# Two layers, the first a routed tree: fifth-level choices by pairs of tiles, and seven zero products ahead of TensorE's work

## What was changed

`choose5` handles two tiles in one call, so that each small operation covers twice the columns; 4 times the parent number plus the base row is worked out once a group (`bases5`), and one subtraction gives the row numbers. The level-4 activations of all four tiles of a group are kept, as are the row numbers of level 5. Tiles 0 and 1 are chosen after the dots of tile 2, tiles 2 and 3 where tile 2 alone was; the call for tile 3 at the head of the next iteration is gone. ScalarE's gelu of tile 3's level-4 picks goes ahead of the level-5 work of tile 0, with the scaling of its rows left where it was. GpSimd issues the gather of tile 1 directly behind that of tile 0. At the start VectorE sets a 128x512 tile to zero, and TensorE multiplies it by itself seven times before it waits for its first input; the products are overwritten.

```diff
@@ -198,11 +198,12 @@
         rel4 = sb("l0_rel4", [P, 2, GT * TREES])
         mx, mw = sb("l0_mx", [P, GT * TREES]), sb("l0_mw", [P, GT * TREES])
         t1, t2 = sb("l0_t1", [P, GT * PICK]), sb("l0_t2", [P, GT * PICK])
-        rel5 = sb("l0_rel5", [P, TREES])
-        idx = {4: sb("l0_idx4", [P, 2, GT * TREES], U32), 5: sb("l0_idx5", [P, SLOTS, TREES], U32)}
+        base45 = sb("l0_base45", [P, 2, GT * TREES])
+        idx = {4: sb("l0_idx4", [P, 2, GT * TREES], U32), 5: sb("l0_idx5", [P, GT, TREES], U32)}
         rows = {4: m["wide"][:].rearrange("p (s t x) -> p s t x", s=SLOTS, t=TREES), 5: sb("l0_rows5", [P, SLOTS, TREES, ROW])}
         pick = {L: sb(f"l0_pick{L}", [P, 2, PICK]) for L in (4, 5)}
-        actv = {L: sb(f"l0_act{L}", [P, 2, PICK]) for L in (4, 5)}
+        actv = {4: sb("l0_act4", [P, GT, PICK]), 5: sb("l0_act5", [P, 2, PICK])}
+        act_of = lambda L, r: actv[L][:, r % (GT if L == 4 else 2), :]
         ftop = sb("l0_ftop", [P, 2, GT, D])
         halfb = sb("l0_halfb", [P, 4])
         gi, gz, gf, c = (sb("l0_" + k, [P, GW]) for k in ("gi", "gz", "gf", "c"))
@@ -224,6 +225,7 @@
 
         x_in = [st(f"x_in{g}", 16) for g in range(NG)]
         early, middle, late = ctx.semaphore("early_in"), ctx.semaphore("middle_in"), ctx.semaphore("late_in")
+        filled = st("warm_operand_filled")
         consts, halved, padded = st("l0_consts"), st("bias_halved"), st("pad_zeroed")
         xn_ready, x_turned, xT_ready = st("xn_ready"), st("x_turned"), st("xT_ready")
         log_full, log_kept, weighed = st("log_full"), st("log_kept"), st("top_weighed")
@@ -333,8 +335,8 @@
                     pool.wait_ge(idx4_ready.sem, idx4_ready.after(r // GT))
                     at = idx[4][:, r // GT % 2, r % GT * TREES:(r % GT + 1) * TREES]
                 else:
-                    pool.wait_ge(idx5_ready.sem, idx5_ready.after(r))
-                    at = idx[5][:, r % SLOTS, :]
+                    pool.wait_ge(idx5_ready.sem, idx5_ready.after(r // 2))
+                    at = idx[5][:, r % GT, :]
                 if r >= SLOTS:
                     pool.wait_ge(spread[L].sem, spread[L].after(r - SLOTS))
                 for p in range(TREES):
@@ -349,11 +351,9 @@
                 if on(g - 1):
                     gather(4, GT * (g - 1) + 3)
                     gather(5, GT * (g - 1) + 0)
+                    gather(5, GT * (g - 1) + 1)
                 if on(g):
                     gather(4, GT * (g) + 0)
-                if on(g - 1):
-                    gather(5, GT * (g - 1) + 1)
-                if on(g):
                     gather(4, GT * (g) + 1)
                 if on(g - 1):
                     gather(5, GT * (g - 1) + 2)
@@ -503,6 +503,12 @@
                     pe.wait_ge(z_kept.sem, z_kept.after(h - NZ))
                 pe.matmul(z_ps[h % NZ][0:2 * NH, :], m["Wab"], m["xT_pad"][:, h * SG:(h + 1) * SG, TAPS - 1:], start=True, stop=True).then_inc(z_full.sem, 1)
 
+            def rehearse(n):
+                for _ in range(n):
+                    pe.matmul(acc[0][:].rearrange("p j d -> p (j d)"), t_[:, 0, :], t_[:].rearrange("p j d -> p (j d)"), start=True, stop=True, skip_group_check=True)
+
+            pe.wait_ge(filled.sem, 1)
+            rehearse(7)
             pe.wait_ge(early, 16 * len(EARLY0))
             pe.wait_ge(consts.sem, 1)
             for g in range(NG + 5):
@@ -650,13 +656,19 @@
                 act.activation(AT[0:wd, slot_of(k), :], log_ps[n % 2][0:wd, :], ACT.Gelu, bias=w["top_bias"][0:wd, k:k + 1]).then_inc(log_kept.sem, 1)
 
             def gelu(L, r):
+                gelu_picks(L, r)
+                scale_rows(L, r)
+
+            def gelu_picks(L, r):
                 act.wait_ge(pick_ready[L].sem, pick_ready[L].after(r))
-                act.activation(actv[L][:, r % 2, :], pick[L][:, r % 2, :], ACT.Gelu).then_inc(act_ready[L].sem, 1)
+                act.activation(act_of(L, r), pick[L][:, r % 2, :], ACT.Gelu).then_inc(act_ready[L].sem, 1)
+
+            def scale_rows(L, r):
                 act.wait_ge(act_ready[L].sem, act_ready[L].after(r))
                 for k in range(PICK):
                     p, f = k // FAN, k % FAN
                     z = rows[L][:, r % SLOTS, p, (FAN + f) * D:(FAN + f + 1) * D]
-                    ins = act.activation(z, z, ACT.Copy, scale=actv[L][:, r % 2, k:k + 1])
+                    ins = act.activation(z, z, ACT.Copy, scale=act_of(L, r)[:, k:k + 1])
                     if k % 4 == 3:
                         ins.then_inc(scaled[L].sem, 1)
 
@@ -700,8 +712,9 @@
             act.wait_ge(middle, 16 * len(MIDDLE0))
             for g in range(NG + 4):
                 if on(g - 3):
+                    gelu_picks(4, GT * (g - 3) + 3)
                     gelu(5, GT * (g - 3) + 0)
-                    gelu(4, GT * (g - 3) + 3)
+                    scale_rows(4, GT * (g - 3) + 3)
                 if on(g - 1):
                     gelu_top(g - 1, 2)
                 if on(g - 2):
@@ -762,6 +775,7 @@
         @block.vector
         def _(dve):
             ch = Chain(ctx, nc, dve, "l0_dve", 0)
+            dve.memset(t_[:], 0.0).then_inc(filled.sem, 1)
             four = lambda ap: ap.rearrange("p (a f) -> p a f", f=FAN)
 
             def dots(L, r):
@@ -817,12 +831,14 @@
                 else:
                     dve.tensor_tensor(idx[4][:, h % 2, :], out, w["base4"][:], ALU.add).then_inc(idx4_ready.sem, 1)
 
-            def choose5(r):
-                dve.wait_ge(act_ready[4].sem, act_ready[4].after(r))
-                moves(actv[4][:, r % 2, :].rearrange("p (j t f) -> p j t f", j=1, f=FAN), 1, mx[:, 0:TREES], t1[:, 0:PICK], t2[:, 0:PICK], mw[:, 0:TREES])
-                at = rel4[:, r // GT % 2, r % GT * TREES:(r % GT + 1) * TREES]
-                ch.link(dve.scalar_tensor_tensor(rel5[:], at, float(FAN), mw[:, 0:TREES], ALU.mult, ALU.subtract))
-                dve.tensor_tensor(idx[5][:, r % SLOTS, :], rel5[:], w["base5"][:], ALU.add).then_inc(idx5_ready.sem, 1)
+            def bases5(h):
+                ch.mark(dve.scalar_tensor_tensor(base45[:, h % 2, :], rel4[:, h % 2, :], float(FAN), w["base5"][:], ALU.mult, ALU.add))
+
+            def choose5(h, q):
+                dve.wait_ge(act_ready[4].sem, act_ready[4].after(GT * h + 2 * q + 1))
+                n = 2 * TREES
+                moves(actv[4][:, 2 * q:2 * q + 2, :].rearrange("p j (t f) -> p j t f", f=FAN), 2, mx[:, 0:n], t1[:, 0:2 * PICK], t2[:, 0:2 * PICK], mw[:, 0:n])
+                dve.tensor_tensor(ids(idx[5][:, 2 * q:2 * q + 2, :]), base45[:, h % 2, n * q:n * (q + 1)], mw[:, 0:n], ALU.subtract).then_inc(idx5_ready.sem, 1)
 
             def scan(h):
                 dve.wait_ge(gate_kept.sem, gate_kept.after(h, 3))
@@ -886,8 +902,6 @@
                 dve.scalar_tensor_tensor(nmr[:, v], mv[:, v, 0], -1.0, rstd[:, v], ALU.mult, ALU.mult).then_inc(scaling.sem, 1)
 
             for g in range(NG + 4):
-                if on(g - 4):
-                    choose5(GT * (g - 4) + 3)
                 if on(g - 2):
                     choose(g - 2, 2)
                 if on(g - 3):
@@ -900,8 +914,9 @@
                 if on(g - 4):
                     dots(5, GT * (g - 4) + 2)
                 if on(g - 3):
-                    choose5(GT * (g - 3) + 0)
+                    bases5(g - 3)
                     dots(4, GT * (g - 3) + 2)
+                    choose5(g - 3, 0)
                 if on(g - 4):
                     dots(5, GT * (g - 4) + 3)
                 if on(g - 3):
@@ -911,14 +926,13 @@
                 if on(g - 2):
                     choose(g - 2, 3)
                 if on(g - 3):
-                    choose5(GT * (g - 3) + 1)
                     dots(5, GT * (g - 3) + 0)
                 if g == NG + 3:
                     weigh_taps()
                 if on(g - 4):
                     raise_f(g - 4)
                 if on(g - 3):
-                    choose5(GT * (g - 3) + 2)
+                    choose5(g - 3, 1)
                 if on(g - 1):
                     choose(g - 1, 1)
                 if on(g) or on(g - 4):
@@ -2344,7 +2358,7 @@
     a["iota"] = np.broadcast_to(np.arange(FAN ** (TOP - 1), dtype=f)[None], (P, FAN ** (TOP - 1)))
     a["first"] = np.broadcast_to(np.tile(np.arange(FAN, 0, -1, dtype=f), TREES)[None], (P, PICK))
     a["base4"] = np.broadcast_to(np.tile(np.arange(TREES, dtype=f) * FAN ** 4 + OFF[4], GT)[None], (P, GT * TREES))
-    a["base5"] = np.broadcast_to(np.arange(TREES, dtype=f)[None] * FAN ** 5 + OFF[5], (P, TREES))
+    a["base5"] = np.broadcast_to(np.tile(np.arange(TREES, dtype=f) * FAN ** 5 + OFF[5], GT)[None], (P, GT * TREES))
     a["iota1"] = np.broadcast_to(np.tile(np.arange(FAN, dtype=f), FAN)[None], (P, PICK))
     a["pen"] = np.where(np.eye(P, dtype=bool), f(MASKED), f(0))
     half = np.arange(0, DH, 2, dtype=f)
@@ -2376,7 +2390,7 @@
 SHAPES0 = dict(
     cols=[P, NCOL], ident=[P, P], pen=[P, P], top_in=[P, TOPW], top_out=[P, 12, D + PICK], top_bias=[P, 12],
```

(2 more changed lines are left out.)

## What the kernel has to compute

```python
# 4 trees (P), fan-out 4, depth 5; G nodes a tree, 4 logits a node
act4 = gelu(x @ W_in.T + b_in).reshape(B, P, G, FAN)
decisions = argmax(act4, axis=-1)
current, nodes, platform = zeros((B, P)), [zeros((B, P))], 0
for d in range(DEPTH):
    moves = take_along_axis(decisions, current[..., None], axis=2)[..., 0]
    next_platform = platform + FAN ** d
    current = next_platform + FAN * (current - platform) + moves
    nodes.append(current)
    platform = next_platform
mask = sum(one_hot(n, G) for n in nodes)
new_logits = (act4 * mask[..., None]).reshape(B, HID) @ W_out.T
```

## Baseline

| what | value |
|---|---|
| median of 3 runs (lowest, highest) | 1480.02 us (1478.56, 1483.22) |
| profiled execution, its time and its span | 1478.64 us, 1476.8 us |
| first layer | about 0 to 565 us of the span |
| window 200 to 525 us: VectorE, ScalarE, TensorE busy | 298.16, 297.22, 265.76 us of 325 |
| 30 to 70 us: TensorE, VectorE busy | 37.39, 12.48 us of 40 |
| granted TensorE clock, 20 to 28 us, 28 to 34 us, 34 to 40 us | 0.50, 0.53, 1.00 |
| mean of one 128x512 logits instruction of TensorE at 34 to 70 us | 637 ns |

### Its profile

One profiled execution on the slowest core, in us unless ns is written; L12 is line 12 of the kernel. 1 busy time (PEld: TensorE's weight loads), 2 busy tenths in 40 slices (PEclk: granted clock), 3 DMA queues, 4 the chain that ended last, 5 costly groups with the idle time before them and its releaser, 6 DMA issues.

```text
span 1476.8 us, 31195 instructions
## 1 busy us (share of the span) xinstructions
PE 1277.1 (86%) x9400; PEld 878.2 (59%) x9400; DVE 1255.6 (85%) x4146; ACT 1222.5 (83%) x3366; POOL 915.2 (62%) x1443
## 2 busy tenths in 40 slices
PE   6998988889897677995799999999999999999986
PEld 3666666666566443442466666666666666666665
DVE  3288898988989983787799999999999999999985
ACT  2368998989989985784698998989989898998985
POOL 0246546464464530577887878778787777878753
PEclk8998999999999687996899999999999999999998
DMA  4269778696787972697010211102111011101243
GB/s 114 101 228 338 249 294 313 224 339 243 272 303 270 390 275 72 181 301 273 22 36 12 46 46 39 42 12 46 46 35 45 14 46 46 35 17 42 71 112 104
DMA packets 152103, 210.18 MB, mean 142 GB/s; under 512 B 68224, under 2 KB 105216, under 8 KB 151808
## 3 DMA queue, kind: packets, MB, share of 16 engines
q0 software_dynamic: 36864, 134.76, 25.0%
q1 hardware_dynamic: 113952, 70.80, 17.4%
q10 hardware_dynamic: 1120, 2.64, 0.5%
HBM read 168.84 MB, written 26.74 MB: 132 GB/s over the span
## 4 chain that ended last, share of the span: by engine, by line
PE 24%; ACT 18%; issue 9%; DVE 1%; POOL 1%; ACTq 0%; DVEq 0%; POOLq 0%
ACT lo_s_ps L1788 6%; PE lo_qk_ps L1483 4%; PE lo_s_ps L1546 4%; PE lo_h_ps L1594 4%; PE lo_o_ps L1584 3%; ACT L1877 3%; ACT lo_sq L1770 2%; PE lo_v_ps L1494 2%; ACT prepared_then_rounds L1848 2%; PE lo_s_ps L1533 1%; PE lo_h_ps L1606 1%; ACT prepared_then_rounds L1796 1%; PE lo_o_ps L1516 1%; PE lo_ft_ps L1566 1%; PE lo_o_ps L1566 1%
## 5 line engine op out<-in xcount | busy, mean ns | idle before, releaser
L341 POOL DMA_INDIRECT wide<-in_table,l_idx x128 | 128.6, 1005 | 194.5 <-DVE l_idx L818 130.5
L1788 ACT ACTIVATE lo_s_ps<-lo_s_ps,lo_nmx,lo_rn 128x128 f32<-128x128 f32 x504 | 219.4, 440 | 2.0 <-DVE lo_nmx L2102 1.6
L341 POOL DMA_INDIRECT l_rows<-in_table,l_idx x128 | 129.8, 1014 | 75.4 <-DVE l_idx L825 38.8
L659 ACT ACTIVATE l_rows<-l_rows,l_act 128x128 f32<-128x128 f32 x512 | 153.1, 387 | 1.0
L659 ACT ACTIVATE wide<-wide,l_act 128x128 f32<-128x128 f32 x512 | 153.1, 387 | 1.0
L776 DVE CUSTOM_DVE_ANT_0 wide<-wide,xn_tok 128x128 f32<-128x128 f32 x512 | 142.6, 346 | 5.3 <-DMA wide<-in_table,l_idx 5.3
L440 PE MATMUL l_S<-pre,l_AT 128*128 128x144 f32 (+3 forms) x832 | 127.5, 304 | 20.2 <-ACT l_AT L650 20.2
L440 PEld LDWEIGHTS l_S<-pre,l_AT 128*128 128x128 f32 (+2 forms) x832 | 114.8, 204 | 49.7 <-ACT l_AT L650 36.1
L776 DVE CUSTOM_DVE_ANT_0 l_rows<-l_rows,xn_tok 128x128 f32<-128x128 f32 x512 | 142.7, 346 | 1.1 <-DMA l_rows<-in_table,l_idx 1.1
L1977 POOL TENSOR_TENSOR lo_de_kS<-lo_de_S,lo_de_ops 128x384 f32<-128x384 f32 x128 | 135.3, 1057 | 10.0
L416 PE MATMUL l_log<-l_xT,top_in 128*128 128x512 f32 (+1 forms) x192 | 112.5, 678 | 18.9 <-ACT l_AT L650 18.1
(11 more groups left out here) (328 smaller groups left out, 3661.5 us busy)
## 6 DMA issues: line engine op xcount, KB each, us to landing
lo_VE<-lo_V SPq DMA_DIRECT2D x64, 128.0 KB, 2.4
scratch_ops<-prepared_then_rounds SPq DMA_DIRECT2D x4, 1792.0 KB, 7.0
lo_de_ops<-scratch_ops SPq DMA_DIRECT2D x16, 448.0 KB, 4.1
lo_de_qo<-scratch_qo SPq DMA_DIRECT2D x16, 256.0 KB, 4.5
scratch_qo<-prepared_then_rounds SPq DMA_DIRECT2D x7, 512.0 KB, 8.4
x_tok<-in_x SPq DMA_DIRECT2D x8, 256.0 KB, 5.5
wide<-in_table,l_idx POOLq DMA_INDIRECT x128, 6.0
l_rows<-in_table,l_idx POOLq DMA_INDIRECT x128, 6.2
```

The lines of the kernel that those rows point to most:

```text
L341: pool.indirect_dma_start(rows[L][:, r % SLOTS, p, :], None, a[f"table{L}"], bass.IndirectOffsetOnAxis(ap=at[:, p:p + 1], axis=0)).then_in ...
L659: ins = act.activation(z, z, ACT.Copy, scale=actv[L][:, r % 2, k:k + 1])
L1788: ins = act.activation(here, here, ACT.Exp, scale=rn[:, v % 2, j, 2 * k + e:2 * k + e + 1], bias=nmx[:, j, e, k:k + 1], accum_out=sums[:, ...
```

## A guess before measuring

The prediction took VectorE's work to be on the path, though not all of it, and TensorE to bound the fill. Gains of 10 us from choices, about 1 in the drain and 4 at the start made 15: 1465 us, between 1455 and 1475.

## Measured

The kernel needs nearly the same time, 0.42% less.

The changed kernel takes 1474.24 us (median of 5 runs, 1472.45 to 1475.84) against 1480.33 us (the kernel before, now a median of 5): a ratio of 0.9958, 95% interval 0.9946 to 0.997, or 4.4 to 8.0 us less. It is faster, but by 6 us where 15 were forecast. The profiled execution has a span of 1472.7 us against 1476.8.

A forecast was written before the change was run, and what follows sets the result against it.

The forecast's parts named there:

- half of VectorE's saved 21 us comes through, 10 us: First layer's groups: cheaper choices save VectorE 2.6 us a group, 21 us over eight; half was forecast to shorten the time.
- the way to lose the saving: At VectorE's wait for the last transposes: saved work only lengthens it; with 4 us lost at the start, 1483 us; slower 0.06.
- the start, net 4 us: Pipeline fill: seven zero products delay first transposes about 4 us, but work behind them loses about 8; net gain 4 us.
- the drain, about 1 us: Drain of the pipeline: tile 3's earlier gelu removes a stall, about 1 us, partly given back by the pair's later gather.
- the pair's later gathers: In the drain: gathering a pair later gives back some of the about 1 us from tile 3's earlier gelu.

## Review

### Why the prediction was right in direction and wrong in size

**Where the 6 us come from.** They come mainly from the drain of the first layer's pipeline, the last three of its eight groups. VectorE merges each finished group into x; from the fifth merge to the last the profile shows 136.8 us before and 133.2 after, 3.6 of the 4.1 us between the two spans. In the middle groups the change brought nothing on balance, 61.1 us a group before and 61.4 after. Two things cancel there: the new order of the calls shortens the period by 1.1 us, and falls of TensorE's granted clock, which came in every middle group of the changed kernel, take more than that.

The period is set by a loop: VectorE's merge and norms, ScalarE's rows that wait for the norms and its list up to its 64x512 gelu, TensorE's work from there to the last transposes of the group, and the merge that waits for them. Moving those transposes ahead of 17 transposing adds and one gate product took the period of the changed kernel to 58.1 us and its time from 0.9958 to 0.9908 of the time before. The amount of VectorE's work in the choices is not on this loop: doing the new choices' arg-max twice, or not at all, left the time where it was (1472.7 and 1474.5 us, beside 1474.2).

**Step: "half of VectorE's saved 21 us comes through, 10 us".** The saving itself was sized about right: a choice took 1.14 us before, four a group, and two pairs of about 1.05 us and one operation of 0.16 take their place, 2.3 us less a group, or 18 us. The share that comes through was wrong: in the middle groups none of the saved work does. VectorE and ScalarE were both busy for 91 to 92% of that stretch, and from this I took VectorE's work to be partly on the path. It became waiting for TensorE: between 150 and 430 us VectorE's waits for it went from 17.4 to 29.7 us, and the one at the merge, which was named as the way to lose the saving, from 13.4 to 20.6. Most of that growth at the merge is the clock's: a merge behind a fall of the clock waited 3.9 us in the kernel before and 4.0 to 4.2 in the changed one, a merge without one 2.2 to 2.6 in the kernel before.

What did help in the middle is the order, with which ScalarE hardly waits for VectorE's dots any more (6.8 us between 150 and 430 us before, none after). In middle periods without a costly fall of the clock the loop took 60.13 us in the kernel before. It took 59.05 us with the new order, whether the choices were doubled, left out, or done by the 12 old operations.

**What the order gained was given back to TensorE's clock.** From the start of ScalarE's rows of norms to the start of its 64x512 gelu the changed kernel took 44.4 us in each of the four middle periods, the kernel before 44.8 to 45.5. From there to the merge the changed kernel took 10.3 us in all five middle groups. The kernel before took 8.6 us in four and 10.3 in one. The clock makes the difference. Windows of the kernel before around one group (from, to, length; busy of TensorE, weight loads, VectorE, ScalarE, GpSimd; then the granted clock):

```profile
352.00:355.00 3.00, 3.00 (x23) 2.37 (x21) 2.94 (x12) 2.30 (x8) 2.39 (x3) 1.00 0.94 308
355.00:358.00 3.00, 3.00 (x22) 2.44 (x23) 2.25 (x11) 3.00 (x12) 2.39 (x3) 1.00 0.89 307
```

and of the changed kernel around the same group:

```profile
352.00:355.00 3.00, 3.00 (x17) 2.21 (x17) 1.89 (x10) 3.00 (x11) 2.39 (x3) 0.74 0.93 308
355.00:358.00 3.00, 3.00 (x19) 2.63 (x18) 0.34 (x1) 3.00 (x12) 1.98 (x3) 0.69 1.00 332
```

The clock falls to half for some 3.5 us just where TensorE is on the loop, and VectorE, with 0.34 us of work in the second window, waits. The one slow group of the kernel before, with its merge at 299.00 us, has the same fall: 0.60 from 294 to 297 us. This costs 1.65 us a group. Periods with another fall, some 13 us ahead of the gelu, were 0.7 us longer than those without; the changed kernel had it in all four periods, the kernel before in three. By these prices, as an estimate, the order gained 4.3 us over the four periods and the clock took 5.6 more than before, which makes the 1.3 us that the middle lost.

The fall between gelu and merge is not a fixed property of the change. With the choices but no products it struck all five groups again; with the choices doubled, left out, or done by the old operations at the new places three; with the pairs but ScalarE's old list two; with the products alone two. In the six profiles with the choices at their new places, once it had struck a group it struck every later middle group; in the two with the choices at the old ones it never struck two in a row. Why is open.

**Step: "the start, net 4 us".** Wrong in what the seven zero products cost and in what they bring. I took their 14 instructions all to run at half clock, 15 us, and to push TensorE's first transposes back by 4. They took 8.17 us, the first ones about 1 us each and the later ones about 0.45, ended 2 us before the first transposes and delayed nothing. The higher clock did not last either: by 12.1 us it had fallen, after a break of 1.95 us. The kernel before with the products alone measured 1.0017 (1.0 to 1.0035) of the time before, and the change without them 0.9971: no gain of theirs shows, and the 4 us were not there. That the clock starts low and is raised by work agrees with the Trainium skill, page "TensorE: Matmul & The Clock Gate", section "Part 1: The HAM clock gate", which calls the throttled state the default.

**Step: "the drain, about 1 us".** Too small: 3.6 us in the two profiles. Four profiles with pairs and ScalarE's new list have a drain of 132.5 to 133.9 us, the two with neither 135.9 and 136.8. Two parts of the change are needed for it. With ScalarE's old list, where tile 3's gelu stands behind the fifth level's work of tile 0, VectorE waited for that gelu (18.0 us in the five middle groups, 6.6 in the drain), its drain took 138.0 us, and the kernel 0.9995 of the time before. With the new order but the 12 old operations for a pair the drain took 135.4 us and the kernel 0.9987. That the pair's later gathers would give some back was right: VectorE's wait for gathered fifth-level rows in the drain grew from 1.1 to 4.7 us.

**What stays open.** The doubled arg-max (about 1.9 us a pair) cost nothing, and the old operations (about 2.3 us) cost most of the gain; what lies between them was not tried. The time to the first merge went from 172.5 to 177.5 us over eight kernels with the transposes in their old place, with no order that follows the change, so the 1.0 us that the fill seems to give is within what single profiles differ by.

### What to carry to other kernels

Two engines that are both over 90% busy do not tell which one's work is on the path: follow one period round, from a wait to what released it and on to the same wait a period later, and count only work on that loop. A cheap test is to do the suspected work twice and to leave it out; if neither moves the time, look at the wait that grew, and move what ends it. Compare periods at the same granted clock: here a gain of 1.1 us a group was hidden by falls that cost 2.4 us in a period that had both. The fill and the drain of a pipeline have loops of their own and are priced apart.

### What the runs showed of the hardware that was not expected

TensorE's granted clock fell to half for about 3.5 us at a time, also in the middle of a busy stretch. In the changed kernel TensorE stood idle for 2.12 us up to 335.5 us, and the clock fell at 336.4. From 335.5 us on its busy row has no break, and the clock fell again at 353.5. The Trainium skill, page "TensorE: Matmul & The Clock Gate", section "HAM oscillation — how this bites in real kernels", ties such falls to breaks in TensorE's work. The fall at 336.4 agrees, with the 2.12 us just before it; at 353.5 no such break shows in the row, whose ends are modelled, and the measured clock decides. At the start the clock row reads 1.00 while a 128x512 instruction takes about 1.0 us, against about 0.45 us a few microseconds later in the changed kernel; durations are to be trusted there, not the row.
